# FFN hidden product split between ScalarE and GpSimd, with all five engine programs in a new order

## What was changed

ScalarE now also takes the up half out of PSUM, scaled by `up_unit`, into `hid`, and GpSimd multiplies it in place with silu(gate). `up_unit` holds the down projection's unit as a factor, so the block scales `h_s` carry it, and VectorE's addition of the down result reads its row scale from `h_s` itself; the small ScalarE instruction that made `h_sigma` is gone, and `h_s` has four buffers. The entries in all five programs are in another order and have other ages: the down matmul goes from age 5 to 6, the query and attention ages rise by one, and the load and the store have ages of their own. One more iteration is walked at the end.

```diff
-A_TURNS = (("q1", "afront", 5), ("sum", "afront", 6), ("q0", "afront", 4))
-OUT_TURNS = (("down", "tile", 5), ("att0", "query", 6), ("att1", "query", 7))
+A_TURNS = (("q1", "afront", 6), ("sum", "afront", 7), ("q0", "afront", 5))
+OUT_TURNS = (("down", "tile", 6), ("att1", "query", 8), ("att0", "query", 7))
...
 # ScalarE
+                if s.tile[3] is not None:
+                    n = s.tile[3]
+                    act.wait_ge(gu_full.sem, gu_full.at(3 * n + 3, pair))
+                    if pair is not None or n >= 2:
+                        act.wait_ge(xq_done.sem, xq_done.at(n - 1, pair))
+                    a_.activation(hid[:, n % 2, :], gu_ps[:, FF:GU], ACT.Copy, scale=up_unit[:, :]).then_inc(up_done.sem, 1)
...
-                    a_.activation(h_sigma[:, n % 4:n % 4 + 1], h_s[:, n % 2, FB:FB + 1], ACT.Copy,
-                                  scale=down_unit[:, :]).then_inc(sigma_done.sem, 1)
...
 # GpSimd
+                if s.tile[0] is not None:
+                    n = s.tile[0]
+                    pool.wait_ge(silu_done.sem, silu_done.at(n + 1, pair))
+                    pool.wait_ge(up_done.sem, up_done.at(n + 1, pair))
+                    g.tensor_tensor(hid[:, n % 2, :], sg[:, n % 2, :], hid[:, n % 2, :], ALU.mult).then_inc(hid_done.sem, 1)
...
 # VectorE
-                    v.scalar_tensor_tensor(out=hid[:, n % 2, :], in0=gu_ps[:, FF:GU], scalar=gu_unit[:, :],
-                                           in1=sg[:, n % 2, :], op0=ALU.mult, op1=ALU.mult).then_inc(hid_done.sem, 1)
...
-                    v.tensor_scalar(h_s[:, n % 2, :], h_am[:, n % 2, :], 1.0 / 6.0, SMALL, ALU.mult,
-                                    ALU.max).then_inc(s_done.sem, 1)
+                    v.tensor_scalar(h_s[:, n % 4, :], h_am[:, n % 2, :], 1.0 / 6.0, small_unit[:, :], ALU.mult,
+                            ALU.max).then_inc(s_done.sem, 1)
...
 # VectorE, once, ahead of the loop
+                    v.tensor_scalar(small_unit[:, :], down_unit[:, :], SMALL, None, ALU.mult)
+                    v.tensor_scalar(up_unit[:, :], w_safe[:, 0:1], down_unit[:, :], 1.0 / (SX * SW), ALU.mult, ALU.mult)
...
 # TensorE
-                        pe.wait_ge(hid_done.sem, hid_done.at(n, pair))
+                        pe.wait_ge(up_done.sem, up_done.at(n, pair))
```

More of the change, by code:

```diff
@@ L83, in __init__ @@
         self.afront = [None] * AGES
+        self.load = [None] * AGES
+        self.store = [None] * AGES
 def schedule():
     slots = []
-    count = dict(tile=0, query=0, front=0, afront=0)
+    count = dict(tile=0, query=0, front=0, afront=0, load=1, store=0)
     info = {"tile": [], "front": []}
@@ L115, in schedule @@
                 start(s, "afront")
+            if j == 0 and 1 <= it + 1 < SEQS:
+                start(s, "load")
+            if j == 0 and 0 <= it - 3 < SEQS:
+                start(s, "store")
             slots.append(s)
@@ L435, in w_bank @@
             return ap if to is None or len(to.shape) == 2 else ap.rearrange("p (c o) -> p c o", o=P)
-        first_front = {s.j - TILES: s for s in slots if s.it < 0 and s.j >= TILES}
-        first_slot = [s for s in slots if (s.it, s.j) == (0, 0)][0]
-        rest = slots[slots.index(first_slot) + 1:]
+        early = [s for s in slots if (-1, TILES) <= (s.it, s.j) <= (0, 0)]
+        rest = slots[slots.index(early[-1]) + 1:]
         def blocks(ap, n):
@@ L507, in emit @@
             def emit(s, pair):
-                if s.j == 0 and 1 <= s.it + 1 < SEQS:
-                    b = s.it + 1
+                if s.query[6] is not None:
+                    turn_probs(s.query[6], 1, pair)
+                if s.load[3] is not None:
+                    b = s.load[3]
                     at = b if pair is None else pair * 2 + b
                     if b >= 2:
-                        last = [n for n, (ffn, seq, t) in enumerate(info["tile"]) if (ffn, seq, t) == (1, b - 2, TILES - 1)][0]
+                        last = [n for n, (ffn, seq, t) in enumerate(info['tile']) if (ffn, seq, t) == (1, b - 2, TILES - 1)][0]
@@ L528, in emit @@
                     sp.dma_start_transpose(hT[:, n % 2, :, :], h_dq[:, n % 2, :]).then_inc(hT_in[n % 2].sem, 16)
[L529 to L547, removed]
+                if s.afront[2] is not None:
+                    turn_tokens(s.afront[2], 0, pair)
             walk(sp, slots, emit)
@@ new lines, in emit @@
+                if s.afront[3] is not None:
+                    b = s.afront[3]
+                    pool.wait_ge(a_shift_done.sem, a_shift_done.at(b + 1, pair))
+                    if pair is not None or b >= 1:
+                        pool.wait_ge(x1_own_done.sem, x1_own_done.at(TILES * b, pair))
+                    pool.sem_inc(pool_passed.sem, 1)
+                    g.tensor_scalar(a_own[:, 0:TILES], a_rstd[:, :], 1.0 / SX, 1.0, ALU.mult, ALU.add).then_inc(a_own_done.sem,
+                            1)
@@ new lines, in emit @@
+                if s.tile[5] is not None:
+                    n = s.tile[5]
+                    act.wait_ge(unit_done.sem, unit_done.at(n + 1, pair))
+                    a_.activation(h_sh[:, n % 2, :, :], twice(h_s[:, n % 4, 0:FB], FB), ACT.Copy, scale=h_unit[:,
+                            n % 2:n % 2 + 1]).then_inc(sh_done.sem, 1)
+                if s.front[2] is not None:
+                    f = s.front[2]
+                    ffn, seq = info['front'][f]
+                    src = x0 if ffn == 1 else x2
+                    act.wait_ge(f_nm_done.sem, f_nm_done.at(2 * f + 1, pair))
+                    if pair is not None or f >= 1:
+                        act.wait_ge(f_ve_done.sem, f_ve_done.at(f, pair))
+                    for t in (0, 1):
+                        a_.activation(f_scrap2[:, t, :], src[:, seq % 2, t, :], ACT.Square, bias=f_nm[:, t:t + 1],
+                                accum_out=f_ss[:, t:t + 1]).then_inc(f_ss_done.sem, 1)
@@ new lines, in emit @@
+                if s.afront[8] is not None:
+                    b = s.afront[8]
+                    act.wait_ge(a_full.sem, a_full.at(turn_sum[b] + 1, pair))
+                    if pair is not None or b >= 1:
+                        act.wait_ge(x1_ready.sem, x1_ready.at(b, pair))
+                    a_.activation(token_sum[:, :], tr_a[:, 0:D], ACT.Copy, scale=1.0 / (SP * SX)).then_inc(a_free.sem, 1)
+                if s.tile[3] is not None:
+                    n = s.tile[3]
+                    act.wait_ge(gu_full.sem, gu_full.at(3 * n + 2, pair))
+                    if pair is not None or n >= 2:
+                        act.wait_ge(hid_done.sem, hid_done.at(n - 1, pair))
+                    a_.activation(sg[:, n % 2, :], gu_ps[:, 0:FF], ACT.Silu, scale=gu_unit[:, :]).then_inc(silu_done.sem, 1)
@@ new lines, in emit @@
+                if s.afront[3] is not None:
+                    b = s.afront[3]
+                    last = [n for n, x in enumerate(info['tile']) if x == (1, b, 3)][0]
+                    act.wait_ge(out_added.sem, out_added.at(max(turn_down[last - 1], turn_down[last]) + 1, pair))
+                    if pair is not None or b >= 1:
+                        act.wait_ge(a_nm_done.sem, a_nm_done.at(2 * b - 0, pair))
+                    for t in (2, 3):
+                        a_.activation(a_scrap1[:, t, :], x1[:, b % 2, t, :], ACT.Copy, accum_out=a_sum[:,
+                                t:t + 1]).then_inc(a_sum_done.sem, 1)
@@ new lines, in emit @@
+                if s.afront[7] is not None:
+                    b = s.afront[7]
+                    act.wait_ge(a_own_done.sem, a_own_done.at(2 * b + 2, pair))
+                    act.wait_ge(a_xs_done.sem, a_xs_done.at(TILES * b + 4, pair))
+                    for t in (2, 3):
+                        a_.activation(x1[:, b % 2, t, :], x1[:, b % 2, t, :], ACT.Identity, scale=a_own[:, t:t + 1],
+                                bias=a_own[:, TILES + t:TILES + t + 1]).then_inc(x1_own_done.sem, 1)
@@ new lines, in emit @@
+                if s.tile[4] is not None:
+                    n = s.tile[4]
+                    act.wait_ge(xq_done.sem, xq_done.at(n + 1, pair))
+                    if pair is not None or n >= 2:
+                        act.wait_ge(q_done.sem, q_done.at(n - 1, pair))
+                    a_.activation(h_y[:, n % 2, :], h_xq[:, n % 2, :], ACT.Abs, scale=LIFT).then_inc(lifted.sem, 1)
+                if s.front[4] is not None:
+                    f = s.front[4]
+                    act.wait_ge(f_s_done.sem, f_s_done.at(f + 1, pair))
+                    if pair is not None or f >= 1:
+                        act.wait_ge(f_dl_done.sem, f_dl_done.at(f, pair))
+                    a_.activation(f_sh[:, :, :], twice(f_s[:, :], XB), ACT.Copy, scale=-SX).then_inc(f_sh_done.sem, 1)
@@ new lines, in emit @@
+                if s.tile[4] is not None:
+                    n = s.tile[4]
+                    dve.wait_ge(lifted.sem, lifted.at(n + 1, pair))
```

(92 more changed lines are left out.)

841 lines of the change are left out of this document (364 added, 477 removed).

## The program it belongs to

```python
def fp4_quant_dequant(x):                      # blocks of 16 along the last dim
    scale = maximum(max(abs(xb)) / 6.0, 1e-12)
    xn = xb / scale
    return _GRID[searchsorted(_MID, abs(xn))] * sign(xn) * scale

def fp4_linear(x, w):
    return einsum('bsk,nk->bsn', fp4_quant_dequant(x), fp4_quant_dequant(w))

def ffn(x):
    gate = fp4_linear(x, w_gate)               # w_gate, w_up: 704 x 256
    y = fp4_linear(x, w_up)
    h = silu(gate) * y
    return fp4_linear(h, w_down)               # w_down: 256 x 704

x = x + 0.5 * ffn(layernorm(x))                # x: 32 x 512 x 256, float32
x = x + attention(layernorm(x))                # per sequence of 512 tokens; v is the input itself
x = x + 0.5 * ffn(layernorm(x))
```

## Where the time went without the edit

| what | value |
|---|---|
| time, median of 3 | 2367.03 us (2366.31 to 2375.18) |
| profiled execution, span | 2372.8 us |
| mean granted TensorE clock | 0.947 |
| TensorE busy | 2049.9 us (86%) |
| VectorE busy | 2135.3 us (90%) |
| ScalarE busy | 1752.3 us (74%) |
| GpSimd busy | 831.4 us (35%) |

### One profiled run, no edit

One profiled execution on the slowest core, in us unless ns is written; L12 is line 12 of the kernel. 1 busy time (PEld: TensorE's weight loads), 2 busy tenths in 40 slices (PEclk: granted clock), 3 DMA queues, 4 the chain that ended last, 5 costly groups with the idle time before them and its releaser, 6 DMA issues.

```text
span 2372.8 us, 45698 instructions
## 1 busy us (share of the span) xinstructions
PE 2049.9 (86%) x12746; PEld 1184.7 (50%) x12746; DVE 2135.3 (90%) x3961; ACT 1752.3 (74%) x4475; POOL 831.4 (35%) x759
## 2 busy tenths in 40 slices
PE   2578998989899898989989899998999988899976
PEld 1244555555555455555555555555555545555543
DVE  5668999999899999989999999998989989999965
ACT  2477887877788787778778777877777877787752
POOL 3233333343233334324334333433433333343321
PEclk6799999999999999999999999999999999999987
DMA  1234444455454445445445444454545444454532
GB/s 55 52 74 80 97 88 99 94 98 102 91 97 87 100 92 99 96 90 99 91 90 100 93 96 96 86 104 83 105 89 98 95 87 98 88 103 97 90 68 61
DMA packets 741595, 214.23 MB, mean 90 GB/s; under 512 B 706464, under 2 KB 741152, under 8 KB 741408
## 3 DMA queue, kind: packets, MB, share of 16 engines
q1 hardware_dynamic: 741408, 212.54, 45.2%
HBM read 19.53 MB, written 16.78 MB: 15 GB/s over the span
## 4 chain that ended last, share of the span: by engine, by line
issue 60%; POOL 15%; DVE 10%; ACT 10%; PE 3%; DMA 1%; POOLq 1%; DVEq 0%; ACTq 0%; SPq 0%
POOL tile_area L612 6%; POOL x_later L618 3%; POOL f_rstd L589 2%; POOL a_rstd L564 1%; ACT a_xs L755 1%; DVE tile_area L1009 1%; ACT xs_hi L793 1%; ACT a_xs L774 1%; PE out_ps L1259 1%; PE gu_ps L1205 1%; DVE f_t L1018 1%; DVE tile_area L1111 1%; ACT L908 1%; ACT L762 1%; ACT f_xn L785 1%
## 5 line engine op out<-in xcount | busy, mean ns | idle before, releaser
L1205 PE MATMUL gu_ps<-wgu_hi,xT 128*128 128x512 f16 (+1 forms) x3072 | 929.4, 364 | 87.1 <-ACT tile_area L908 41.6
L612 POOL TENSOR_TENSOR tile_area<-tile_area,h_rs 128x704 f32<-128x704 f32 x256 | 381.9, 1492 | 1229.9 <-DVE h_rs L1060 1229.9
L1205 PE MATMUL gu_ps<-wgu_lo,xT 128*128 128x512 f16 (+1 forms) x1536 | 559.2, 364 | 0.0
L1205 PEld LDWEIGHTS gu_ps<-wgu_hi,xT 128*128 128x128 f16 x3072 | 302.5, 98 | 423.4 <-ACT tile_area L908 52.5
L1259 PE MATMUL out_ps<-wd_hi,hT 128*128 128x256 f16 x1536 | 370.2, 283 | 86.8 <-DMA hT<-h_dq 45.0
L1259 PE MATMUL out_ps<-wd_lo,hT 128*128 128x256 f16 (+1 forms) x1536 | 384.4, 284 | 0.0
L1111 DVE SCALAR_TENSOR_TENSOR tile_area<-gu_ps,gu_unit,tile_area 128x704 f32<-128x704 f32 x256 | 237.6, 928 | 53.9 <-PE gu_ps L1205 28.6
L717 ACT ACTIVATE h_y<-tile_area 128x704 bf16<-128x704 f32 x256 | 200.9, 785 | 79.5 <-POOL tile_area L612 78.1
L908 ACT ACTIVATE tile_area<-gu_ps,gu_unit 128x704 f32<-128x704 f32 x256 | 213.6, 834 | 50.8 <-PE gu_ps L1205 50.3
L1124 DVE TENSOR_REDUCE h_am<-tile_area 128x44 f32<-128x704 f32 x256 | 226.3, 884 | 6.7
L1009 DVE SCALAR_TENSOR_TENSOR tile_area<-h_y,tile_area 128x704 f32<-128x704 bf16 x256 | 226.7, 885 | 2.8 <-ACT h_y L717 2.5
(11 more groups left out here) (170 smaller groups left out, 4007.2 us busy)
## 6 DMA issues: line engine op xcount, KB each, us to landing
x<-in_L_attn_x SPq DMA_DIRECT2D x32, 512.0 KB, 4.0
out<-x_later SPq DMA_DIRECT2D x32, 512.0 KB, 3.6
hT<-h_dq SPq DMA_TRANSPOSE x256, 3.6
pT<-p SPq DMA_TRANSPOSE x128, 3.1
xT<-f_dq SPq DMA_TRANSPOSE x64, 4.3
w_raw<-in_L_ffn_w_down SPq DMA_DIRECT2D x1, 704.0 KB, 7.5
w_raw<-in_L_ffn_w_gate SPq DMA_DIRECT2D x1, 640.0 KB, 4.6
w_raw<-in_L_ffn_w_up SPq DMA_DIRECT2D x1, 640.0 KB, 5.7
```

The costliest lines, as they stand in the source:

```text
L612: g.tensor_tensor(blocks(h_xq[:, n % 2, :], FB), blocks(hid[:, n % 2, :], FB), per_block(h_rs[:, n % 2, 0:FB], FB), ALU.mult).then_inc(xq_ ...
L1205: ins = t_.matmul(dst, x, y, start=(i == 0), stop=(i == len(todo) - 1))
```

## Expected

The prediction took VectorE as the limit before and TensorE after, with VectorE and ScalarE close behind. From 2367 us it took 75 for the shorter stretch and 20 for closer packing, and added 9 for the deeper pipeline: 2281 us, between 2200 and 2350.

## Timing with the edit

New time over old: 1.113, so slower.

The changed kernel takes 2639.44 us (median of 4, 2637.91 to 2641.74) against 2368.85 us of the kernel before (median of 4): the ratio is 1.113 with a 95% interval of 1.111 to 1.116. It is slower by 271 us. The profiled execution has a span of 2636.1 us.

What follows compares the result with a forecast made beforehand.

Steps and rivals of the forecast that it cites:

- VectorE sets the pace: Steady stretch of the kernel before: VectorE, busy 373.7 of 400 us, limits it, with TensorE 13 us behind.
- the change takes 0.93 us per tile from it: Product moved off VectorE: saves 0.93 us per tile, 41.8 us of the 400 us stretch.
- TensorE's longer waits end with VectorE work: Waits on TensorE: 12.6 us end with the down addition, 5.9 with the product that the change moves.
- 0.3 us per tile are lost beside GpSimd's product: Two VectorE products into h_dq take 0.52 and 0.85 us; 0.3 us per tile was read as loss to GpSimd.
- with twice the GpSimd work another 0.3 us is charged: VectorE beside GpSimd's second product: a further 0.3 us per tile, bringing VectorE from 332 to about 346 us.
- 346 forecast: VectorE's busy time in the stretch after the change, including the added charge: about 346 us.
- TensorE leads: After the change TensorE is busiest, with 361 us of unchanged work; the stretch takes 387 us, 8.4 us per tile.
- GpSimd's second product costs 1.49 us: New 128x704 product on GpSimd: 1.49 us each, taking GpSimd from 146 to about 215 us of the stretch.
- ScalarE's eviction costs what the Silu eviction does: New up eviction on ScalarE: 0.83 us, like the Silu eviction of the same shape; ScalarE goes from 311 to about 340.
- The strongest way to slower: GpSimd's second product delays VectorE's half-precision products by 1.49 us, the longer path delays gate/up matmuls: 2420 us; slower: 0.09.
- The free VectorE time lets the new order pack closer: Whole kernel: freed VectorE time may let the new order pack closer, saving another 20 us.

## Looking back

### Why the prediction was wrong

The cause of the 271 us is that GpSimd's operations which read SBUF and VectorE's operations with both inputs in SBUF run one after the other and not side by side, and that the changed kernel makes many more of them meet. The prediction was 2281 us, between 2200 and 2350, and 2639 us were measured. With both of GpSimd's products per tile (the one into h_xq, which the kernel before has too, and the new one of silu(gate) and the up half) turned into writes of about the same length, in the same order and behind the same waits, the kernel took 2327 us, 313 us less than the changed kernel and 43 us less than the kernel before. With the new product alone turned into a write it took 2528 us, 111 us less. So a good third of the 313 us went with the reads of the new product, and the rest when those of the product into h_xq went too. The timelines agree: of some 386 us for which VectorE's operations were held up in the changed kernel, 108 lie beside the new product and 278 beside operations that GpSimd did before as well; in the kernel before it was 92 us.

VectorE's operations that are named here: h_t and h_q round a hidden tile, f_t, f_q and f_sl quantize the front of a sequence, qT_lo is the low part of a query, and the low product into h_dq is the second of two half-precision products per tile. In the old order only the last was held up. In the new one the product into h_xq meets f_t and one qT_lo, the new product f_q, the other qT_lo and some h_t, GpSimd's addition into x1 meets f_sl, and most of what h_t lost it lost beside the older f_xq and xs_lo.

Of this the Trainium skill, SBUF — State Buffer, section "Who interferes with whom", says: "A DVE instruction with two SBUF inputs contends with a GpSimd instruction that reads SBUF, not with one that only writes it". The traces agree: f_t took 2.40 us beside a product and 1.20 us beside a write. The same section of the Trainium skill calls the shared port pair an exclusive lock. The trace agrees, with f_sl, 0.28 us of work, at 2.42 us behind an addition of GpSimd, ending 0.14 us after it.

Point by point:

- VectorE sets the pace, and the change takes 0.93 us per tile from it: the product was taken off it, but its busy time rose from 2135 to 2188 us. Without the product it would have been 1898 us; the 291 us on top are 1.14 us per tile. Of the 291, 15 belong to h_s, which reads one more operand. VectorE's idle time rose as well, by 210 us.
- TensorE's longer waits end with VectorE work, 12.6 and 5.9 us: only in part. In the same stretch TensorE's weight loads waited 10.2 us for ScalarE's rho and 9.6 us for its Silu eviction.
- 0.3 us per tile are lost beside GpSimd's product, and with twice the GpSimd work another 0.3 us is charged: this is the step that failed. The collision had been seen, but the 0.3 us were read off two means, 0.52 and 0.85 us. In the kernel before, the low product into h_dq took 0.5 us in 195 of 256 tiles and 1.6 to 2.3 us in the other 61; in 32 of these it met the product into h_xq, in 29 xs_lo. In the 195 it was entered just ahead of GpSimd's product, or as that was ending, and went free. Two tiles of the kernel before, VectorE and then GpSimd:

```profile
1209.01 1.73 DVE L1078 TENSOR_TENSOR h_dq<-h_q,h_sl 128x704 f16<-128x704 f16 x1
...
1235.04 0.46 DVE L1078 TENSOR_TENSOR h_dq<-h_q,h_sl 128x704 f16<-128x704 f16 x1
```

```profile
1208.98 1.39 POOL L612 TENSOR_TENSOR tile_area<-tile_area,h_rs 128x704 f32<-128x704 f32 x1 [8.50 <-DVE h_rs L1060]
...
1235.20 1.54 POOL L612 TENSOR_TENSOR tile_area<-tile_area,h_rs 128x704 f32<-128x704 f32 x1 [6.90 <-DVE h_rs L1060]
```

So the loss is not a share that grows with GpSimd's work. It is nothing or the whole rest of GpSimd's operation, and the order decides which. In the new order the low product into h_dq got free (0.83 to 0.46 us in the mean, 96 us in all), and longer losses came: h_t 0.42 us per tile in the mean, f_t, f_q and f_sl 1.09, 1.00 and 1.00 us per front, qT_lo 1.13 and 0.73. The charge was 0.3 us per tile and the measured growth 1.14, nearly four times as much. That VectorE was busy for 346.8 us of the stretch, with 346 forecast, is chance: these are 41 tiles of 8.5 us each, and not 46 of 7.5.
- TensorE leads, with 361 us of work in a stretch of 387: it had 325 of 400, and the stretch held 41 tiles instead of 46. The prediction took the new limit from TensorE's busy time, and not from the chain that feeds it. The stretched operations stand in the chain from VectorE's front through the transpose to the gate/up matmuls, and TensorE's wait for that transpose rose from 23 to 253 us. With the front's operations moved to where they meet no operation of GpSimd, that wait fell from 36.4 to 8.7 us in 400, and the time by 90 us. The wait is not the whole price, though: with the new product as a write it was still 232 us, with the time 111 us lower.
- GpSimd's second product costs 1.49 us: undisturbed it took 1.67 us, and 1.95 in the mean. The 1.49 us were those of a product whose second input is one value for 16 columns. It matters little beside the rest.
- ScalarE's eviction costs what the Silu eviction does, 0.83 us: right, 0.84 us, and ScalarE is not the limit (1877 of 2636 us).
- The strongest way to slower named a mechanism of the right kind, GpSimd holding VectorE up for 1.49 us, but named only the half-precision products; the operations caught were those with two inputs in SBUF, in single and in half precision. It gave 2420 us.
- The free VectorE time lets the new order pack closer, 20 us: it was not free. When nothing collides with the per-tile work of GpSimd the order does well: the 2327 us lie near the 2281 us forecast. That run leaves out the products' arithmetic and some collisions that the kernel before has too, so it is not a version to be had. Even there VectorE was idle for 405 us and TensorE waited 124 us for the transpose, against 238 and 23 us in the kernel before: the new order and the longer way leave waits of their own, and the runs do not separate these two.

Open: how the 271 us divide between the order and the product. The 108 and 278 us above are times of single operations and not of the kernel. Putting the old division back in the new order took 3316 us, for another reason (the gate/up matmuls waited 836 us for VectorE's late product), and tells nothing on it. The product in the old order, with its result used, was not tried.

### What to carry to other kernels

Before work is moved from VectorE to GpSimd, list the VectorE operations that have both inputs in SBUF and can run while GpSimd reads (one with a single input, f_s, was held up too); each pair that meets is charged the whole rest of the other's operation, not a share. A mean of many instances hides this, so look at single ones in the order of time. An idle share of 65% on GpSimd is not room: a spare product of 1.7 us per tile that nothing waits for cost 305 us; as a write of the same length it cost 216 us, mostly through its place in GpSimd's queue, so its reads cost 89. If the move is made, give the places beside GpSimd's reads to VectorE operations with an input from PSUM or to reductions, and keep them free of the chain that feeds TensorE. In the changed kernel the block maximum over 128x1024 in SBUF took 1.22 us whether it was entered beside such a read or not, and a maximum over 1024 columns of PSUM as much.

### What the runs showed of the hardware

- The exclusion goes both ways: GpSimd's x1 addition took 3.27 us in the mean after, 2.36 before, and the product of silu(gate) and the up half 1.95 instead of 1.67. It goes by whole instructions: after the change f_sl took 0.3 us in 34 fronts of 64 and 2.4 us in the other 30.
- The size of the operation shut out is of no account: s_mneg on 128x2 took 1.42 us in the mean with a spare GpSimd product per tile in the kernel before, 0.22 without.
- A one-input operation can wait too, and for a write: f_s<-f_am, 128x64 from SBUF to SBUF, took 0.185 us in the kernel before, 0.86 in the mean with the spare product and 0.60 with a write of 128x1900 in its place. VectorE and GpSimd with that write, in the order of time:

```profile
1218.57 1.10 DVE L1089 TENSOR_SCALAR f_s<-f_am 128x64 f32<-128x64 f32 x1
```

```profile
1216.62 1.39 POOL L614 TENSOR_TENSOR tile_area<-tile_area,h_rs 128x704 f32<-128x704 f32 x1 [2.52 <-DVE h_rs L1066]
1217.94 1.68 POOL L619 MEMSET spare<- 128x1900 f32 x1
```

GpSimd's product has ended at 1218.01; f_s, entered at 1218.57, ends at 1219.67, 0.05 us behind the write. The Trainium skill, SBUF — State Buffer, section "Who interferes with whom", counts tensor_scalar among the operations that can enter the 2-port modes, and says that VectorE in such a mode contends with GpSimd; this row agrees.
